# An embed fed by four interleaved chunks of 64 channels, with its bias table built on the matrix engine

## The diff under test

Every chunk now holds 64 channels on 128 partitions: a channel lies on two neighbouring partitions, one with the pixel rows 0 and 1 of each patch, the other with rows 2 and 3, which the loads write in runs of 1 KB. A chunk is normalized with its own scale and shift, so there are four chains of statistics instead of two, each of 16 pieces: the first ahead of the embed, the others in units 0 to 20. A chunk serves eight units, whose weights are loaded in the matching order. Chunks 2 and 3 are issued in halves behind the weight loads, which wait for embed units. The hidden layer of the bias table is now a TensorE product of a grid of row and column positions with the turned first-layer weights; ScalarE (14 pairs of blocks) and VectorE (2 pairs) take its relu from PSUM, and the eight heads come from four matmuls side by side. GpSimd makes only four blocks of the grid; its row blocks are cut in parts, all read from x in HBM, and are begun at the weight pair of units 4 to 7. The bias of the first two heads is loaded after normalization 24 instead of behind the embed.

```diff
--- before.py
+++ after.py
...
+KT_IN = 3 + 8
...
 TAB_STEPS = -(-REL // TAB_ROWS)
-HID_ON_VECTOR = 6
-IN_PARTS = (0, 1, 2, 6, 7)
+GRID = TAB_ROWS * REL
+TAB_GROUPS = 2
+TAB_PAIRS = 2 * TAB_GROUPS * KT
+RELU_ON_VECTOR = (1, 3)
+GRID_ON_VECTOR = 4
+CHUNKS = 4
 SUBS = 32
 W_SLOTS = 4
...
-STATS_DONE_AT = len(STATS_AFTER) - 1
+STATS_AFTER = [2, 3, 3, 4, 4, 0, 2, 2, 2, 2, 3, 3, 2, 0, 2, 2, 2, 2, 3, 3, 2]
+CHAIN_AT = {5: 1, 13: 2, 21: 3}
...
+        lent = [("hid_c", [128, 4, GRID], f32), ("tab", [128, TAB_GROUPS, GRID], f32), ("w1_turned", [128, CPB], f32r),
+                ("w1_parts", [128, KT, 128], f32r), ("rel_parts", [128, 2, REL], f32r), ("at_row", [128, REL + 1], f32),
+                ("at_col", [128, REL], f32), ("group_part", [128, 8, 8], f32), ("rel_masks", [128, 3], f32)]
...
+        chunks = image[:, :, :].rearrange("k o (j n) -> k (o j) n", j=2)
+        chunk_planes = chunks.rearrange("k j (h l w q) -> k j l q h w", l=2, w=WP_, q=PT)
...
         def embed_plane(e):
-            k, qp = divmod(e, 2)
-            i, nh = divmod(k, 2)
-            return i // 4, i % 4, 2 * qp, nh
+            return e // 8, e // 4 % 2, 2 * (e % 2), e // 2 % 2
...
+        def relu_done(n):
+            if n in RELU_ON_VECTOR:
+                return s["relu_dve"], RELU_ON_VECTOR.index(n) + 1
+            return s["relu_act"], n + 1 - sum(m < n for m in RELU_ON_VECTOR)
+        def grid_ready(cb):
+            return (s["grid_dve"], cb + 1) if cb < GRID_ON_VECTOR else (s["grid_pool"], cb - GRID_ON_VECTOR + 1)
+        def relu_operands(n):
+            step, half = divmod(n, 2)
+            return (hid[step % 3][:, 2 * half:2 * half + 2, :],
+                    PS[n % 3][:, :].rearrange("p (b n) -> p b n", b=2)[:, :, 0:GRID])
+        def grid_operands(cb):
+            shape = [128, TAB_ROWS, REL]
+            return (rel_grid[:, cb, :].rearrange("k (r c) -> k r c", c=REL),
+                    at_row[:, TAB_ROWS * cb:TAB_ROWS * cb + TAB_ROWS].unsqueeze(2).broadcast_to(shape),
+                    at_col[:, :].unsqueeze(1).broadcast_to(shape))
...
-            def load_x(k, pieces=1):
-                ch, part = divmod(k, 8)
-                rows = 16 // pieces
-                for first in range(16 * part, 16 * part + 16, rows):
-                    name = f"x_in{k}" if pieces == 1 else f"x_piece{(first - 16 * part) // rows}"
-                    sp.dma_start(image[:, ch, W * first:W * (first + rows)].rearrange("c (h w) -> c h w", w=W),
-                                 x[128 * ch:128 * ch + 128, first:first + rows, :]).then_inc(s[name], 16)
+            def load_chunk(j, part, parts):
+                rows = HP // parts
+                name = f"x_in{2 * j - 2 + part}" if j else f"x_piece{part}"
+                for i in range(2):
+                    src = x[64 * j:64 * j + 64, PT * rows * part:PT * rows * (part + 1), :].rearrange("c (h i l) w -> c h i (l w)", i=2, l=2)
+                    sp.dma_start(chunks[i:128:2, j, 2 * W * rows * part:2 * W * rows * (part + 1)]
+                                 .rearrange("c (h n) -> c h n", n=2 * W), src[:, :, i, :]).then_inc(s[name], 16)
...
+                j, qp = divmod(w, 2)
+                j, row = divmod(j, 2)
+                first = 8 * (j // 2) + 2 * row + qp
+                sp.dma_start(w_raw[:, w % W_SLOTS, :], a["w_embed"][first:first + 5:4, 64 * (j % 2):64 * (j % 2) + 64, :].rearrange("i c n -> c i n"))\
+                    .then_inc(s[f"w_in{w % W_SLOTS}"], 16)
...
+            sp.dma_start(consts[:, 0:256], a["consts"][:, 0:256]).then_inc(s["const_in"], 16)
             sp.dma_start(table_in[:, :], a["table_in"]).then_inc(s["table_inputs"], 16)
-            sp.dma_start(vec[:, 0:12], a["columns"]).then_inc(s["table_inputs"], 16)
-            for k in range(8):
-                load_x(k, 4 if k == 7 else 1)
-                if k == 7:
...
-            for w in range(W_SLOTS):
-                load_embed_w(w)
-            for k in range(8, 16):
-                if k == 16 - late:
-                    sp.wait_ge(s["tab_mm"], TAB_STEPS)
-                if k >= 14:
-                    load_embed_w(W_SLOTS + k - 14)
-                load_x(k)
-            load_embed_w(W_SLOTS + 2)
-            load_embed_w(W_SLOTS + 3)
-            sp.dma_start(w_qkv[:, :, :], a["w_qkvt"].rearrange("(k p) o -> p k o", p=128)).then_inc(s["wqkv_in"], 16)
-            sp.dma_start(w_proj[:, :, :], a["w_projt"].rearrange("(k p) o -> p k o", p=128)).then_inc(s["wproj_in"], 16)
+            for part in range(4):
+                load_chunk(0, part, 4)
+            load_embed_w(0)
+            load_embed_w(1)
+            sp.dma_start(vec[:, 0:12], a["columns"]).then_inc(s["columns_in"], 16)
+            load_chunk(1, 0, 2)
+            load_embed_w(2)
+            load_embed_w(3)
+            load_chunk(1, 1, 2)
+            sp.dma_start(consts[:, 256:], a["consts"][:, 256:]).then_inc(s["rest_in"], 16)
...
-            sp.wait_ge(s["tab_out"], 16)
-            load_window(0)
-            for w in range(W_SLOTS + 4, 16, 2):
-                load_embed_w(w)
-                load_embed_w(w + 1)
-                for h in range(w - 7, min(w - 5, HEADS)):
+            windows_after = {1: (0,), 2: (1,), 3: (2,), 4: (3, 4, 5), 5: (6, 7)}
+            for i in range(6):
+                load_embed_w(W_SLOTS + 2 * i)
+                load_embed_w(W_SLOTS + 2 * i + 1)
+                if i == 0:
+                    sp.wait_ge(s["tab_out"], 16 * TAB_GROUPS)
+                if i == 2:
+                    sp.wait_ge(s["tab_mm"], TAB_GROUPS * KT)
+                    sp.dma_start(w_qkv[:, :, :], a["w_qkvt"].rearrange("(k p) o -> p k o", p=128)).then_inc(s["wqkv_in"], 16)
+                    sp.dma_start(w_proj[:, :, :], a["w_projt"].rearrange("(k p) o -> p k o", p=128)).then_inc(s["wproj_in"], 16)
+                if i < 4:
+                    load_chunk(2 + i // 2, i % 2, 2)
+                for h in windows_after.get(i, ()):
                     load_window(h)
...
-            sp.wait_ge(s["xl_done"], plane_parts(SUBS - 1))
+            sp.wait_ge(s["c_done"], 24)
             load_bias(sp, 0)
+            load_bias(sp, 1)
...
             nc.gpsimd.memset(power, -0.5).then_inc(s["power_done"], 1)
-            pool.wait_ge(s["pre_done"], 2 * KT)
-            for cb in range(TAB_STEPS):
-                if cb >= len(hid):
-                    pool.wait_ge(s["tab_mm"], cb - len(hid) + 1)
-                for kt in range(KT - 1 if cb < HID_ON_VECTOR else KT):
-                    nc.gpsimd.tensor_tensor(*hidden_units(cb, kt), ALU.add).then_inc(s["hid_pool"], 1)
+            nc.gpsimd.memset(w1_parts[:, :, :].bitcast(f32), 0.0).then_inc(s["zeros_done"], 1)
+            nc.gpsimd.memset(at_row[:, REL:REL + 1], 0.0).then_inc(s["zeros_done"], 1)
+            pool.wait_ge(s["zeros_done"], 3)
+            pool.wait_ge(s["prep_done"], 8)
+            pool.wait_ge(s["grid_dve"], GRID_ON_VECTOR - 1)
+            for cb in range(GRID_ON_VECTOR, TAB_STEPS):
+                nc.gpsimd.tensor_tensor(*grid_operands(cb), ALU.add).then_inc(s["grid_pool"], 1)
...
-            def rstd_x(ch):
-                pool.wait_ge(s["veps_done"], ch + 1)
-                nc.gpsimd.tensor_tensor(rstd[:, ch:ch + 1], veps[:, ch:ch + 1], power[:, ch:ch + 1], ALU.pow)\
+            def rstd_x(j):
+                pool.wait_ge(s["veps_done"], j + 1)
+                nc.gpsimd.tensor_tensor(rstdx[:, j:j + 1], vepsx[:, j:j + 1], power[:, 0:1], ALU.pow)\
                     .then_inc(s["rstd_done"], 1)
...
-            pool.wait_ge(s["power_done"], 1)
-            rstd_x(0)
-            for w in range(2):
-                weight_low(w, w + 1)
+            def store_table(g):
+                pool.wait_ge(s["tab_done"], g + 1)
+                pool.dma_start(bass.AP(d_tab.tensor, 4 * GRID * g, [[GRID, 4], [TAB_STEPS * GRID, 32], [1, GRID]]), tab[:, g, :])\
+                    .then_inc(s["tab_out"], 16)
...
             def slot_free(n):
-                if LOADS_RESIDENT <= n + ROW_SLOTS < LOADS:
+                if n + ROW_SLOTS < LOADS:
                     pool.wait_ge(s["rows_step"], made)
                     load_rows(pool, n + ROW_SLOTS)
-            def take_rows(n):
-                nonlocal last_ready
+            def take_rows(n, part):
+                nonlocal first, last_ready
                 ch, k = divmod(n, ROW_LOADS)
                 rows, weight = x_rows[:, n % ROW_SLOTS, :, :], row_weights(k)
-                if n >= LOADS_RESIDENT:
+                if part == 0:
                     pool.wait_ge(*rows_loaded(n))
-                src = rows if n >= LOADS_RESIDENT else image_rows(ch, k)
-                if k == 0:
-                    first = step(nc.gpsimd.tensor_tensor(dct_sums[:, 0, :, :], src, weight[0], ALU.mult))
+                    first = step(nc.gpsimd.tensor_tensor(rows if k else dct_sums[:, 0, :, :], rows, weight[0], ALU.mult))
+                elif k == 0:
+                    if part == 1:
```

(243 more changed lines are left out.)

188 lines of the change are left out of this document (55 added, 133 removed).

## The program it belongs to

```python
B, C, H, W = 8, 256, 128, 128; P = 4; HEADS = 8; HD = 32; CPB_HIDDEN = 512     # Hp = Wp = 32, N = 1024
# layer 0: xn = group norm of x, 32 groups of 8 channels over the whole image
z = einsum('bchpwq,ocpq->bohw', xn.reshape(B, C, Hp, P, Wp, P), w_embed) + b_embed
table = relu(rel @ cpb_w1.T + cpb_b1) @ cpb_w2.T       # 63*63 relative positions, 512 hidden, 8 heads
bias = table[idx]                                       # [HEADS, N, N]
q, k, v = split(z @ w_qkv.T + b_qkv)
a = softmax(q @ k.T * HD ** -0.5 + bias) @ v @ w_proj.T + b_proj
x = x + einsum('bchw,copq->bohpwq', a, w_unembed) + b_unembed
# layer 1: xn = group norm of the new x
spectral = einsum('bchw,fhw->bcf', xn, basis)           # 4 low cosine planes
x = x + xn * sigmoid(mean_f(w2 @ relu(w1 @ spectral)))
```

## The kernel as it stood

| what | us |
|---|---|
| measured runs | 508.15 and 510.87, median 509.51 |
| profiled execution, its own time | 512.95 |
| span of its slowest core (core 5) | 511.2 |
| TensorE busy | 428.9 (84%) |
| VectorE busy | 332.3 (65%) |
| ScalarE busy | 258.1 (50%) |
| GpSimd busy | 346.0 (68%) |
| embed matmuls, first and last start | 41.5 and 140.9 |
| VectorE waiting in the embed for ScalarE's high part | 35.0 |

### Its profile

The page is one execution under the profiler, slowest core; times in us unless marked ns, Lnnn a source line. Parts: engine busy times, 40 slices in busy tenths (PEclk is TensorE's granted clock), DMA queues, the critical chain, the costliest instruction groups (busy, mean ns, idle before and its releaser), DMA issues.

```text
span 511.2 us, 6320 instructions; the slowest of 8 cores (492.8 to 511.2 us)
## 1 busy us (share of the span) xinstructions
PE 428.9 (84%) x2316; PEld 289.2 (57%) x2316; DVE 332.3 (65%) x452; ACT 258.1 (50%) x336; POOL 346.0 (68%) x215
## 2 busy tenths in 40 slices
PE   7899989799987999999999999779999999950000
PEld 4126757688745566666556665438887888840000
DVE  4978994444231667867777788865599999868000
ACT  3679787899222668767766877441010000008400
POOL 5974473999999999999999999999995000000000
PEclk8999999999997888888888889998999999985555
DMA  7999964434349989999827534369711111006999
GB/s 195 321 317 332 317 148 81 83 81 102 69 122 204 210 215 272 231 247 304 229 68 217 141 114 154 124 207 306 293 59 41 42 42 41 1 0 262 351 349 350
DMA packets 39486, 92.59 MB, mean 181 GB/s; under 512 B 19928, under 2 KB 20248, under 8 KB 34456
## 3 DMA queue, kind: packets, MB, share of 16 engines
q1 hardware_dynamic: 35824, 78.95, 53.3%
q0 software_dynamic: 3632, 13.24, 9.3%
HBM read 70.02 MB, written 21.07 MB: 178 GB/s over the span
## 4 chain that ended last, share of the span: by engine, by line
POOL 58%; issue 16%; PE 7%; ACT 5%; DVE 5%; DMA 2%; ACTq 0%; SPq 0%; POOLq 0%; DVEq 0%
POOL dct_sums L527 14%; POOL dct_sums L508 14%; POOL x_rows L510 11%; POOL x_rows L504 11%; PE wide L1068 3%; POOL x_rows L291 3%; PE banks L1051 3%; ACT image L740 3%; DMA image<-in_x 2%; DVE bn L765 2%; POOL w_low L462 2%; DVE x_split L817 2%; POOL dct_sums L519 2%; ACT x_split L629 1%; POOL dct_sums L557 1%
## 5 line engine op out<-in xcount | busy, mean ns | idle before, releaser
L895 DVE CUSTOM_DVE_ANT_0 logit<-wide,bias 128x1024 f32<-128x1024 f32 x64 | 78.4, 1224 | 52.4 <-PE wide L1131 50.4
L684 ACT ACTIVATE prob<-logit,neg_max 128x1024 f32<-128x1024 f32 x64 | 73.6, 1150 | 48.2 <-DVE neg_max L895 48.2
L1068 PE MATMUL wide<-x_split,w_high 128*128 128x512 f32 x256 | 80.9, 397 | 5.7 <-POOL w_low L462 3.8
L1143 PEld LDWEIGHTS wide<-consts,prob 128*128 128x128 f32 x512 | 63.2, 153 | 33.2 <-ACT prob L684 27.4
L1245 PE MATMUL wide<-z,w_high 128*128 128x512 f32 x256 | 80.8, 397 | 0.9 <-DVE image L965 0.9
L1143 PE MATMUL wide<-consts,prob 128*128 128x128 f32 x512 | 79.8, 307 | 0.7 <-ACT prob L684 0.6
L508 POOL TENSOR_TENSOR dct_sums<-dct_sums,x_rows 128x1024 f32<-128x1024 f32 x30 | 71.6, 2388 | 0.7
L527 POOL TENSOR_TENSOR dct_sums<-dct_sums,x_rows 128x1024 f32<-128x1024 f32 x30 | 71.8, 2393 | 0.2
L510 POOL TENSOR_TENSOR x_rows<-x_rows,consts 128x1024 f32<-128x1024 f32 x30 | 57.9, 1931 | 2.3
L1068 PEld LDWEIGHTS wide<-x_split,w_high 128*128 128x128 f32 x256 | 46.7, 188 | 19.3 <-DVE x_split L817 9.0
L1131 PE MATMUL wide<-k_stack,q_stack 96*128 96x512 f32 x128 | 51.1, 484 | 3.7 <-DMA k_stack<-k_stack 2.9
(11 more groups left out here) (164 smaller groups left out, 652.8 us busy)
## 6 DMA issues: line engine op xcount, KB each, us to landing
image<-in_x SPq DMA_DIRECT2D x23, 1024.0 KB, 18.5
x_out<-image SPq DMA_DIRECT2D x16, 1024.0 KB, 18.3
x_rows<-in_x POOLq DMA_DIRECT2D x25, 512.0 KB, 7.6
image<-in_x SPq DMA_DIRECT2D x16, 512.0 KB, 8.8
bias<-bias_windows SPq DMA_DIRECT2D x32, 240.0 KB, 7.2
w_raw<-in_w_embed SPq DMA_DIRECT2D x16, 256.0 KB, 3.1
w_raw<-in_w_unembed SPq DMA_DIRECT2D x16, 256.0 KB, 2.7
late_parts<-late SPq DMA_DIRECT2D x4, 512.0 KB, 7.4
```

The lines of the kernel that those rows point to most:

```text
L684: nc.scalar.activation(prob[:, t % 2, :], logit[:, t % 2, :], ACT.Exp, bias=mn[:, t:t + 1], scale=-1.0, accum_out=total[:, t:t + 1]).then_ ...
L895: nc.vector.tensor_tensor_reduce(out=logit[:, t % 2, :], in0=score_ps[:, :], in1=bias[:, h % 2, off:off + N], scale=1.0, scalar=3.0e38, op ...
L1068: ins = nc.tensor.matmul(PS[oh][:, 512 * nh:512 * nh + 512], parts[wt][:, q, 128 * oh:128 * oh + 128], x_split(e)[:, xt, q, :], start=e in ...
L1143: ins = nc.tensor.transpose(turn_ps[t % 2][:, 128 * mt:128 * mt + 128], prob[:, t % 2, 128 * mt:128 * mt + 128], ident)
```

## Timing with the edit

The edit cost 3.5% of the run time.

The changed kernel took 1.0349 times the time of before (95% interval 1.0264 to 1.0434): some 18 us more, where 12.5 us less had been forecast. The medians are 531.02 us (11 runs, 523.22 to 533.05) and 510.33 us (10 runs). In some executions one half of the cores runs at a lower granted clock; all ratios, and the times of the experiments, leave those out, so a ratio can differ from that of two medians.

The account below looks back on a forecast made before the run. The kernel was taken as bound in sequence: table, embed, attention, unembed, end. The embed ending 12 us earlier plus about 0.5 us from earlier bias loads gave 509.5 - 12.5 = 497 us, range 489 to 505.

Parts of the forecast that it names:

- The start of the embed: Ahead of the embed: ScalarE free near 27 us, statistics done by about 25, first matmul at about 32 us, 9 to 10 earlier.
- VectorE inside the embed: Units 0 to 20: 48 statistics and low parts keep VectorE some 64 us against TensorE's 56; embed 96 to 97 us.
- The waits for the late halves: In the embed: waits of 3 us for the late halves of chunks 2 and 3, added to 93 us.
- GpSimd: In the embed: no longer holds up weight pieces; finishes row blocks earlier, but nothing reads them for 65.8 us, so no gain.
- The strongest way to be slower: 1 KB runs land at half rate, chunks stall VectorE, embed stretches to 115 us: 519 us; slower by over 2% given 0.05.

## Looking back

### Why the prediction was wrong

**The cause.** The late halves of the image are issued behind weight loads that wait for embed units, and they take longer to land than the lead that this leaves. The changed kernel issued one half of 2 MB after each four units; VectorE wanted it 2 to 8 us later (8.1, 1.8, 4.0 and 1.8), the half landed 10 to 17 us after its issue, and the next half could not be issued before the units behind the stall were done. That made four stalls: VectorE waited 36.8 us for the late halves on the slowest core, and the embed took 136 us instead of 99. Issuing each half one place (four units) earlier, with a block of constants ahead of them, cut those waits to 3.2 us (and brought a new one of 7.3 us, for the second half of chunk 1, which is issued just ahead), brought the last embed matmul from 169.2 to 146.4 us, and took the time from 1.0349 (1.0264 to 1.0434) to 1.0019 (0.997 to 1.0068) times that of before: 17 of the 18 us that were lost. The constants are hardly what did it: in the changed kernel TensorE waited only 2.6 us for the weight parts that hang on them, and with the halves eight units earlier and the constants left behind them, the wait for the image was 2.3 us and the time 505.97 us.

**The second cause.** The chunks are written in runs of 1 KB. With the place of issue as changed, runs of 8 or 16 KB took the ratio from 1.0349 to 1.0228, some 6 us, with intervals that overlap; with the halves one place earlier they took it from 1.0019 to 0.9837 (0.9782 to 0.9891), 9 us and clear of noise (the long-run kernels lay other pixels on the partitions, so they show a time and no result). The Trainium skill, "DMA: Bandwidth & Descriptors", section "Specifications", gives 512 B as the smallest transfer for line rate. 1 KB lies above that, and still these 9 us hang on the run length here; the measurement decides. With the halves one place earlier, the kernel with 1 KB runs moved 244 GB/s in its first 30 us and the one with long runs 273 GB/s, on the slowest core of each, and its SP queue had issued everything up to the first half of chunk 2 by 44.1 us against 16.6. How much of the 9 us is the slower transfer and how much the later issue is open.

**The start of the embed: right.** The prediction put the first embed matmul at 32 us, from a relu at the price of ScalarE's 1027 ns pass and half the bytes ahead of the first statistics. It came at 33.0 us on the slowest core and at 35.7 us on core 3. The steps held too: on the slowest core ScalarE was done with the table at 27.1 us (27 had been forecast) and the 16 statistics ended at 23.8 us (25).

**VectorE inside the embed: right as a floor.** It was costed at 1.22 us for a low part and 0.68 us for a statistic, 64 us in units 0 to 20, and an embed of 96 to 97 us. With the halves issued one place earlier and in long runs, the embed took 97 to 102 us on the eight cores, with the same 48 statistics in it. That kernel took 0.9837 times the time of before, a gain of 8 us where 12.5 had been forecast.

**The waits for the late halves: the step that failed.** The prediction allowed 3 us for the waits for the late halves of chunks 2 and 3. 36.8 us were measured. It gave no working for the 3 us and did not hold the time from issue to landing against the lead that the program gives. The page of before had that time: a 1 MB image load landed 18.5 us after its issue in the median (while several were queued), and the first took 11.1 us. Against a lead of at most 8 us, each of those numbers promises a stall at each of the four halves.

**The clock after a stall: left out.** In the 12 matmuls after each of the first three stalls the granted clock stood at or near the lower of its two levels (0.50, 0.53 and 0.51; 0.50 is 1.2 GHz, 1.00 is 2.4). They took 5.50, 5.40 and 5.50 us and not 2.67 us, which is what 12 take where TensorE runs 45 in 10 us: 8 us lost beside the stalls. The 24 after the fourth took 7.19 us at 0.78, some 2 us more than at full clock. The Trainium skill, "TensorE: Matmul & The Clock Gate", section "HAM oscillation — how this bites in real kernels", describes bursts of matmuls that each start slow behind a wait for a transfer; this trace agrees, with these clocks.

**GpSimd: half right, and the miss without a price.** It was no longer to hold up weight pieces: TensorE's waits for them went from 3.8 to 2.6 us, and to 0.9 us with the halves one place earlier. It was also to finish its row sums earlier. It finished them at 436.2 us, where the kernel before had them at 391.3. The stalls explain a part: with the halves one place earlier it was at 412.3 us, still later than before. Nothing needed them for another 37.8 us.

**The strongest way to be slower.** It named 1 KB runs at half the rate, a stretched embed and 519 us. The time came out on that side, and the stretch was in the embed, but the run length explains only the smaller part (not half the rate, but 244 against 273 GB/s in the first 30 us); the larger is the place of issue, which it didn't name.

**What the tests leave open.** With the halves a place earlier but in 1 KB runs, weight pieces came late (14.3 us of ScalarE's waits); whether another order of the queue would bring back some of the 9 us that long runs gained was not tried. The earlier halves and the earlier constants were never tried apart at that place. Cutting the first nine row loads to an eighth left 521.05 and 525.23 us and 35.0 us of waits for the image (38.5 with full rows), so that traffic is at most a small part. With the halves eight units earlier, of which one execution stands behind the time, the wait for the image fell to 2.3 us but a load of constants behind them held GpSimd's weight split, and TensorE with it, for 15.9 us.

### What to carry to other kernels

Where a load is issued behind a wait for compute, lay its time from issue to landing, as the trace has it for loads of that size in that company, beside the time from its issue to its first reader; if it is longer, expect the stall to come back once per load, each postponing the next issue, as it did here four times. Moving loads ahead can move the stall to what now queues behind them, or to the load just ahead of them, so put small loads that gate an engine (constants, weight pieces) first; here that was done for the constants alone. Count for each stall of TensorE also the slow matmuls behind it.

### What was not expected of the hardware

- The length of a run matters at 1 KB: 9 us of some 505 in two kernels that differ in nothing but the runs and the pixels in them, with 17 MB of image loaded (some 6 us, not clear of noise, in another such pair).
- Issuing a DMA isn't free of the load's shape: an image load in 1 KB runs held SP's queue for up to 7.8 us, in long runs for up to 2.2 us, and what SP has to issue next is late by that.
- A transfer of 260 KB kept GpSimd waiting for 27.8 us when it stood behind some 12 MB of image on the same queue: SP came to issue it only at 46.3 us. Behind 8 MB, in the changed kernel, the wait was 13.8 us, and ahead of the last half of chunk 1 it was 4.4 us.
